# Attention with softmax over heads: four heads at a time, scores computed twice, three batches in flight

### Which function is being tuned?

```python
def _L3_xattn_ref(query, key, value, mask, Wq, bq, Wk, bk, Wv, bv, Wo, bo):
    Q = _split_heads(query @ Wq + bq, B)      # 8 x 16 x 256 x 16
    K = _split_heads(key @ Wk + bk, B)
    V = _split_heads(value @ Wv + bv, B)
    energy = jnp.einsum('bhqd,bhkd->bhqk', Q, K) / scale
    energy = jnp.where(mask == 0, jnp.asarray(NEG_INF, energy.dtype), energy)
    attention = jax.nn.softmax(energy, axis=1)
    x = jnp.einsum('bhqk,bhkd->bhqd', attention, V)
    x = x.transpose(0, 2, 1, 3).reshape(B, -1, D_MODEL)
    return x @ Wo + bo
x = _layernorm(x + _L3_xattn_ref(x, ctx_1024, ctx_1024, mask_Bx1xSxS2_if1, ...), axis=-1)
```

### Which lines change?

The weights of the stage are no longer padded to 32 columns for each head. Q is kept in two copies, each with the rows of every second head set to zero by a scale of 0 or 1, so that a block of 32 rows gives the scores of one head; the scores of four heads are made from four row blocks, each into a bank of its own. Maxima over heads are taken by VectorE straight from PSUM (the first pair of heads is copied by ScalarE). The maximum is split into two bf16 parts; the scores are made a second time, and minus one times each part is added to them in PSUM by a matmul with a negated identity. ScalarE takes exp from PSUM, two heads in one instruction. Subtractions on GpSimd and VectorE are gone, as are the per-head copies. A turn works on three batches: scores of m, exp and sums of m - 1, values of m - 2. PSUM holds three pairs of banks for both kinds of scores and one ring for all projections.

```diff
@@ -2565,6 +2569,11 @@
+HEAD_OPS = [(kind, t) for t in range(4) for kind in ("s", "u")]
+HEAD_PAIRS = dict(zip(HEAD_OPS, [(1, 0), (2, 1), (0, 2), (1, 0), (2, 1), (0, 2), (1, 0), (1, 2)]))
+HEAD_RING = [("xt", -1), ("v", 1), ("y", 3), ("kq0", -1), ("kq1", -1)]
...
+    D, SL, PC, GROUPS, SCALE = 16, 32, 4, 4, 0.25
+    WIDE = QT * S
...
+        minus = sb("minus", [P, P], BF16)
...
+        xb, xt, ct, ctv = sb("xb", [P, QT, DM]), sb("xt", [P, FC, S]), sb("ct", [P, FC, S]), sb("ctv", [P, FC, S])
+        qz, kz = [sb(f"qz{i}", [P, FC, 2, S]) for i in range(2)], [sb(f"kz{i}", [P, FC, S]) for i in range(2)]
+        v = [sb(f"v{i}", [P, QT, HEADS // 2, 3 * D]) for i in range(2)]
+        v_all = [sb(f"v_all{i}", [P, QT, DM]) for i in range(2)]
+        e = [sb(f"e{i}", [P, HEADS, WIDE]) for i in range(2)]
+        top, total_pair, total_new = (st.spare(1, 2, WIDE)[:, 0] for _ in range(3))
+        low, total = sb("low", [P, WIDE]), sb("total", [P, WIDE])
+        high_part, low_part = ([sb(f"{n}{i}", [P, WIDE], BF16) for i in range(2)] for n in ("high_part", "low_part"))
+        unif, share = ([sb(f"{n}{i}", [P, WIDE]) for i in range(2)] for n in ("unif", "share"))
+        ot = sb("ot", [P, FC, S])
         stats, mv, rstd = sb("stats", [P, NT, 6]), sb("mv", [P, NT, 2]), sb("rstd", [P, NT])
+        ring, ps_o = ps("ring", [P, 2, S]), ps("ps_o", [P, FC, S])
+        pairs = [ps(f"pair{i}", [P, 2, WIDE]) for i in range(3)]
...
+        def turns(eng, turn, rounds=2):
+            for m in range(3):
+                turn(m, m % 2)
+            with eng.Fori(0, rounds) as g:
+                for j in range(2):
+                    turn(g * 2 + (3 + j), (3 + j) % 2)
+            for m in range(3 + 2 * rounds, B + 3):
+                turn(m, m % 2)
...
+        def group(m, t, back, lag):
+            if known(m) and not 0 <= (m - back) * GROUPS + t - lag < B * GROUPS:
+                return None
+            at = t - lag
+            n = m - back if at >= 0 else m - (back + 1)
+            return n, at % GROUPS, n * GROUPS + at % GROUPS
...
+            def turn(m, par):
+                if of_batch(m, -2):
+                    pool.wait_ge(done["xt"], m + 2)
+                    bring_x(m + 2)
+                if of_batch(m, 1):
+                    pool.wait_ge(mask_loaded, m * 16)
+                    wait_past(pool, pv_done, (m - 3) * GROUPS + 3)
+                    pool.tensor_scalar(unif[1 - par][:, :].rearrange("p (a b) -> p a b", a=QT), mask_i[:, :, :], 0.0, 1.0 / HEADS,
+                                       ALU.is_equal, ALU.mult)
+                    pool.drain().then_inc(mask_used, 1)
+                    pool.sem_inc(mask_made, 1)
+                if of_batch(m, 0):
+                    wait_past(pool, done["v"], m)
+                    bring_v(m)
+                if of_batch(m, -2):
+                    pool.wait_ge(done["kq"], 2 * (m + 2))
+                    bring_k(m + 2)
...
+            def banks_free(m, op, half):
+                pair, at = HEAD_PAIRS[op][half], HEAD_OPS.index(op)
+                for back in range(1, 4 * len(HEAD_OPS)):
+                    kind, t = HEAD_OPS[(at - back) % len(HEAD_OPS)]
+                    n = m + (at - back) // len(HEAD_OPS) - (kind == "u")
+                    if pair in HEAD_PAIRS[kind, t] and (not known(m) or 0 <= n < B):
+                        break
+                    if known(m) and n < -1:
+                        return
+                half = HEAD_PAIRS[kind, t].index(pair)
+                if kind == "u":
+                    pe.wait_ge(exp_done, (n * GROUPS + t) * 2 + half + 1)
+                elif t == half == 0:
+                    pe.wait_ge(first_taken, n + 1)
+                else:
+                    pe.wait_ge(s_taken, n * 7 + 2 * t + half)
+            def keys(n, c, to):
+                src = core.ctx_t if known(n) and n == 0 else ct
+                for f in range(FC):
+                    pe.matmul(to[:, 0, :], wk[:, f, c * P:(c + 1) * P], src[:, f, 0:S], start=f == 0, stop=f == FC - 1)
+            def queries(c, to):
+                for f in range(FC):
+                    mm = pe.matmul(to[:, 1, :], wq[:, f, c * P:(c + 1) * P], xt[:, f, :], start=f == 0, stop=f == FC - 1)
+                mm.then_inc(done["kq"], 1)
...
+            def project(m, c):
+                ring_free(m, f"kq{c}")
+                if c == 0:
+                    pe.wait_ge(k_brought, m + 1)
+                    pe.wait_ge(taken["xt"], m + 2)
+                keys(m + 1, c, ring)
+                queries(c, ring)
...
+            def output(m):
+                ring_free(m, "y")
+                pe.wait_ge(o_taken, 2 * (m - 2))
+                for i in range(QT):
+                    for c in range(FC):
+                        pe.matmul(ring[:, i, :], ot[:, c, i * P:(i + 1) * P], wo[:, c, :], start=c == 0, stop=False)
+                    mm = pe.matmul(ring[:, i, :], core.ones_row[:, 0:P], bo, start=False, stop=True)
+                mm.then_inc(done["y"], 1)
+            def head_scores(kind, t, par):
+                c, h = t // 2, t % 2
+                for j in range(PC):
+                    rows = slice(j * SL, (j + 1) * SL)
+                    out = pairs[HEAD_PAIRS[kind, t][j // 2]][:, j % 2, :]
+                    for k in range(QT):
+                        mm = pe.matmul(out[:, k * S:(k + 1) * S], kz[par][rows, c, k * P:(k + 1) * P], qz[par][rows, c, h, :],
+                                       start=k == 0 or kind == "s", stop=kind == "s", skip_group_check=kind == "u")
+                return mm
+            def scores(m, par, t):
+                if t % 2 == 0:
+                    pe.wait_ge(taken["kq"], 2 * m + t // 2 + 1)
+                if known(m) and m == 0 and t == 1:
+                    pe.wait_ge(taken["kq"], 2)
+                for half in range(2):
+                    banks_free(m, ("s", t), half)
+                head_scores("s", t, par).then_inc(s_done, 1)
+            def less_top(m, par, t):
+                found = group(m, t, 1, 0)
+                if not found:
+                    return
+                n, _, g = found
+                if t == 0:
+                    pe.wait_ge(parts_ready, n + 1)
+                    if known(n) and n == 0:
+                        pe.wait_ge(consts_ready, 2)
+                for half in range(2):
+                    banks_free(m, ("u", t), half)
+                head_scores("u", t, 1 - par)
+                for half in range(2):
                     for j in range(2):
...
+                        to = pairs[HEAD_PAIRS["u", t][half]][:, j, :]
+                        for part in (high_part, low_part):
+                            mm = pe.matmul(to, minus[:, :], part[1 - par][:, :], start=False, stop=part is low_part,
+                                           skip_group_check=True)
+                    mm.then_inc(u_done, 1)
+            def values(m, par, t):
+                found = group(m, t, 2, 1)
+                if not found:
+                    return
+                n, tt, g = found
+                vp = par if t >= 1 else 1 - par
+                c, h = tt // 2, tt % 2
+                if h == 0:
+                    pe.wait_ge(taken["v"], n + 1)
+                    pe.wait_ge(mask_made, n + 1)
+                    wait_past(pe, o_taken, 2 * n + c)
                     for k in range(QT):
...
+                        pe.matmul(ps_o[:, c, :], v_all[vp][:, k, c * P:(c + 1) * P], unif[vp][:, k * S:(k + 1) * S],
+                                  start=k == 0, stop=False, skip_group_check=True)
+                pe.wait_ge(prob_done, g * 2 + 2)
                 for j in range(PC):
...
                     for k in range(QT):
...
+                        mm = pe.matmul(ps_o[j * SL:(j + 1) * SL, c, :], v[vp][:, k, c * PC + j, h * D:h * D + SL],
+                                       e[vp][:, tt * PC + j, k * S:(k + 1) * S], start=False, stop=h == 1 and k == QT - 1,
+                                       skip_group_check=True)
+            def turn(m, par):
+                for t in range(GROUPS):
+                    less_top(m, par, t)
+                    if t == 0 and of_batch(m, -1):
+                        ring_free(m, "xt")
+                        pe.wait_ge(x_brought, m + 1)
+                        turn_x(xb)
+                    if t == 1 and of_batch(m, 3):
+                        output(m)
+                    if t >= 2 and of_batch(m, -1):
+                        project(m, t - 2)
+                    if t < 3 and of_batch(m, 0):
+                        scores(m, par, t + 1)
+                    if t == 3 and of_batch(m, -1):
+                        scores(m + 1, 1 - par, 0)
+                    values(m, par, t)
+                    if t == 0 and of_batch(m, 1):
+                        project_v(m)
...
+            turn_x(core.x)
+            for c in range(FC):
+                keys(0, c, home[c])
+            pe.wait_ge(taken["xt"], 1)
```

(180 more changed lines are left out.)

238 lines of the change are left out of this document (45 added, 193 removed).

### What did one profiled run look like?

How to read it: one execution, slowest core, us unless ns; L and a number is a source line. 1 busy time by engine, 2 the same in 40 slices (tenths; PEclk the granted TensorE clock), 3 DMA queues, 4 the chain that set the end, 5 groups by cost and what they waited for, 6 DMA issues and landing times. The chain is left out here.

```text
span 3540.9 us, 60049 instructions
## 1 busy us (share of the span) xinstructions
PE 2874.7 (81%) x20602; PEld 2069.9 (58%) x20664; DVE 1954.8 (55%) x5928; ACT 1427.6 (40%) x3306; POOL 459.0 (13%) x415
## 2 busy tenths in 40 slices
PE   6998897795799988965778879827997897789875
PEld 5776564695566665643545656525775665556542
DVE  2555555103255564568876755553223564898974
ACT  5775443021266555531115435412221334555523
POOL 0000111000000001000001021130101201553430
PEclk9999998556899999997889989958999998899985
DMA  2000100131200000010010000000100000000000
GB/s 93 1 0 27 42 18 1 72 143 48 103 1 1 0 1 28 0 37 1 0 41 1 0 9 1 0 32 1 51 26 1 22 0 10 6 3 6 3 1 24
DMA packets 25813, 75.69 MB, mean 21 GB/s; under 512 B 10923, under 2 KB 12210, under 8 KB 20918
## 3 DMA queue, kind: packets, MB, share of 16 engines
q1 hardware_dynamic: 25654, 73.67, 5.7%
HBM read 71.57 MB, written 2.10 MB: 21 GB/s over the span
## 5 line engine op out<-in xcount | busy, mean ns | idle before, releaser
L2546 DVE SCALAR_TENSOR_TENSOR x_res<-l2f_ps_y,l2f_by_e,x_res 128x256 f32<-128x256 f32 x128 | 56.0, 479 | 235.5 <-PE l2f_ps_y L2402 235.5
L2667 POOL TENSOR_TENSOR l3x_e<-l3x_e,l3x_low 128x512 f32<-128x512 f32 x96 | 163.4, 1738 | 138.1 <-DVEq L2856 138.1
L1293 DVE CUSTOM_DVE_ANT_0 l1a_s_sb<-l1a_ps_s,causal 128x128 f32<-128x128 f32 (+1 forms) x256 | 76.0, 353 | 135.2 <-PE l1a_ps_s L1147 135.0
L2735 PE MATMUL l3x_ps_o<-l3x_e,l3x_v 128*32 128x256 f32 x512 | 101.5, 431 | 51.2 <-DVE l3x_e L2829 51.1
L2829 DVE TENSOR_TENSOR l3x_e<-l3x_e,l3x_share 128x512 f32<-128x512 f32 x128 | 140.1, 1150 | 0.8
L2852 DVE TENSOR_TENSOR arena<-l3x_e,arena 128x1024 f32<-128x1024 f32 x96 | 120.2, 1252 | 35.2 <-ACT l3x_e L2792 25.3
L2720 PE MATMUL l3x_ps_s<-l3x_qt,l3x_kt 128*128 128x256 f32 x512 | 120.6, 396 | 5.8 <-ACT l3x_v L2775 5.8
L819 DVE CUSTOM_DVE_ANT_0 l0x_masked<-l0x_pair,l0x_table 128x256 f32<-128x256 f32 x256 | 90.8, 420 | 61.4 <-PE l0x_pair L539 60.9
L819 DVE CUSTOM_DVE_ANT_0 l1x_masked<-l1x_pair,l1x_table 128x256 f32<-128x256 f32 x256 | 90.7, 420 | 59.3 <-PE l1x_pair L539 59.0
L1283 DVE TENSOR_TENSOR l0a_s_sb<-l0a_s_sb,causal 128x512 f32<-128x512 f32 x64 | 44.8, 699 | 135.8 <-ACT l0a_s_sb L1224 135.8
L1238 ACT ACTIVATE l1a_p_sb<-l1a_s_sb,l1a_row_min 128x128 f32<-128x128 f32 (+1 forms) x256 | 112.5, 443 | 0.2
(11 more groups left out here) (728 smaller groups left out, 7263.0 us busy)
## 6 DMA issues: line engine op xcount, KB each, us to landing
l0f_w<-in_l0f_w_first SPq DMA_DIRECT2D x16, 1024.0 KB, 6.6
l0f_w<-in_l0f_w_second SPq DMA_DIRECT2D x8, 1024.0 KB, 5.7
l2f_wd<-in_l2f_wd SPq DMA_DIRECT2D x8, 768.0 KB
arena<-in_l0f_w_slot SPq DMA_DIRECT2D x2, 2048.0 KB, 7.7
arena<-in_l2f_wu SPq DMA_DIRECT2D x4, 682.0 KB
arena<-in_l2a_rpb SPq DMA_DIRECT2D x1, 2144.0 KB
l2a_rpb_t<-in_l2a_rpb_t SPq DMA_DIRECT2D x1, 2144.0 KB, 8.9
x_res<-in_x_tiles SPq DMA_DIRECT2D x1, 2048.0 KB, 7.3
```

The costliest lines, as they stand in the source:

```text
L1293: last = dve.tensor_tensor_reduce(s_sb[t % 2][:, j, cols], ps_s[j][:, cols], core.causal[:, i, 0:KEYS[i]], 1.0, 3e38, ALU.add, ALU.min, ro ...
L2667: pool.tensor_tensor(at, at, low[:, :, :], ALU.subtract).then_inc(sub_done, 1)
L2735: mm = pe.matmul(out[j * SL:(j + 1) * SL, 0, :], v[par][:, k, h, :], e[par][:, h, k, :], start=False, stop=k == QT - 1, skip_group_check=True)
```

### How long did it take before?

| | before |
|---|---|
| time, median of 3 | 3537.04 us (3536.06 to 3547.45) |
| profiled execution, its own time | 3542.63 us |
| profiled execution, span | 3540.9 us |
| TensorE matmul busy | 2874.7 us (81%) |
| VectorE busy | 1954.8 us (55%) |
| ScalarE busy | 1427.6 us (40%) |
| GpSimd busy | 459.0 us (13%) |

### Faster or slower?

Run time went down by 2.3%.

The kernel takes 3456.97 us (3456.71 to 3466.51, median of 4 executions) against 3539.4 us before (3536.06 to 3547.45, four executions; the 3537.04 us above are the median of three of them): 82.4 us less, a ratio of 0.977 with a 95% interval of 0.9746 to 0.9795. Where in the kernel these 9.5 us lie is open; if all of them lay in the changed stage, its turns would be about 1 us shorter in the other executions than they are read here (an estimate, 9.5 us over eight turns).

The account below looks back on a forecast made before the run. VectorE was taken to bound the stage, busy 48.0 of 52 us a batch. Saving 12 us for each of eight batches, 96 us, plus some 8 us from a lighter start, gave about 105 us: 3432 us, between 3408 and 3466 us.

Parts of the forecast that it names:

- VectorE sets the pace before, and its multiplications of 512 columns are stretched: Changed stage, old kernel: VectorE busy 48.0 of 52 us a batch; multiplications 1150 ns for 512 columns, against 1252 for 1024.
- The 45 us of TensorE: Changed stage, old kernel: TensorE taken as busy for 44.9 of the 52 us of a batch.
- A batch before takes 52 us: Changed stage, old kernel: a steady batch takes 52 us, the base from which the gain was counted.
- VectorE costs 36 to 37 us a turn after: Changed stage, new kernel: 27.5 us of 1024-wide passes, reciprocal 3.35 us, about seven half-wide passes at 0.65 us, and statistics.
- TensorE costs about 33 us a turn: New stage: scores 8.8 us, identity products 6.8, values 4.1, projections, output, bias and uniform parts about 13 us.
- A turn takes 40 us: New stage: VectorE and TensorE wait for each other and don't overlap fully, so a turn was estimated at 40 us.
- A third batch in flight costs little in filling: New stage's start and end: one more turn of filling costs little, as first and last turns are part-full.
- A lighter start gives back 8 us: Start of the changed stage: without padded K, some 8 us are given back.
- 96 us: Changed stage: predicted steady-state gain, 12 us for each of eight batches.
- The strongest way to the other side: New stage: three PSUM pairs make four-head steps serial, 55 us a turn, about 3565 us; slower had chance 0.04.

### Why the direction and the size were right, and which terms were not

The main cause of the measured outcome is that the subtraction of the maximum left GpSimd, whose passes had slowed VectorE's own. In the kernel before, VectorE was busy for 49.2 of the 54.1 us of a batch, and 12.8 us of that were its own passes slowed by GpSimd's: a multiplication of 512 columns took 1150 ns on average and 688 ns once GpSimd's twelve subtractions a batch were left out. That edit alone took the kernel before from 3545.5 to 3474.0 us, 71 us, with nothing else of the rewriting; the rewriting gained 82 us. The two can't simply be subtracted: with only that edit a steady batch took 43.3 to 43.9 us and the stage 376.0 us from its first scores to the next stage, with the whole rewriting 44.75 and 387.1 us, and the rewriting makes up for it with 15.9 us at the start. With passes of GpSimd on a tile that nobody reads or waits for, the same kernel took 3527.9 us, so some 54 of the 71 us are the slowing itself; the other 16 or so, the lighter passes of that kernel and the wait of exp for GpSimd, were not told apart. The kernel after does the subtraction on TensorE and keeps VectorE at 34.1 us a turn. It is also less open to GpSimd: with twelve GpSimd passes a turn given back to it VectorE's busy time grew by 4.9 us a turn, where they add 10 us a batch to the kernel before, and the time by some 23 us.

Point by point, for what the prediction said:

- VectorE sets the pace before, and its multiplications of 512 columns are stretched: right. It was busy for 91% of a batch, and with GpSimd's subtractions left out its busy time fell to 36.4 us and a steady batch to 43.3 to 43.9 us. The 45 us of TensorE that stood beside it were in part the same wait: the 64 records of its matmuls with V were busy for 12.3 us a batch, and for 4.5 us in that kernel.
- A batch before takes 52 us: too small. This was the width of a window that I had laid over the trace, and the batches start 54.12 us apart. Eight times 2.1 us, 17 us, were missing from the gain.
- VectorE costs 36 to 37 us a turn after: right to two or three us, 34.1 us measured. There were six half-wide passes and not seven, and the bf16 copy of 512 columns took 0.43 us, below the 0.65 us set for such a pass.
- TensorE costs about 33 us a turn: right, 33.9 us busy in a turn of 42.3 us that ran mostly at full clock (0.92 granted in its mean).
- A turn takes 40 us: the step that failed most, 44.75 us measured, 38 us over eight turns. The 40 us were an estimate of how far the engines overlap, and it was near for a TensorE at full clock: with idle matmuls in its wait, the clock stayed at 1.00 and a turn took 40.6 us. What was left out is that the plan itself makes TensorE wait, and that its clock falls there. At the head of a turn it has nothing to do until VectorE has finished the sum over heads, its reciprocal (3.35 us) and the first multiplications. It waits 5.9 to 6.0 us, and the granted clock falls to 0.50. The work right behind the wait (values, V projection, second scores, products, output projection) is the stretch that VectorE waits for next: 6.3 us in the short turns, 10.4 us in the long ones, 4.2 us at full clock. The fallen clock so costs some 4 us a turn. The trace shows it in the score matmuls of four heads: 2.10 us behind the wait and 1.17 us later. What in the chip sets the clock, and how long a wait must be for it to fall, was not shown.
- A third batch in flight costs little in filling: wrong by 12.7 us. Beyond eight steady turns the stage spends 29.1 us, against 16.4 us before, as part-full turns of 30.6 and 31.7 us and an emptying of 82 us show.
- A lighter start gives back 8 us: right in kind, 15.9 us measured. The stage no longer waits for GpSimd's copies and cleared tiles, nor for sixteen writes of 32 rows into a padded K ahead of the first scores (7.7 us on ScalarE); some 3.4 us of the 15.9 are the first V projection, which only moved behind the first scores and counts in the filling.

So 96 us, plus 17 for the longer batch, less 38 for the slower turn, less 12.7 for filling, give the 62.3 us by which the stage became shorter between its first scores and the next stage; with the 15.9 us won at the start and less 2.1 us lost elsewhere that is the 76.1 us between the spans. The medians lie 82.4 us apart, as the profiled execution of the kernel after was 9.5 us above its median and that of the kernel before 3.2 us. The forecast gain was 105 us and the measured one 82.4 us. That it came so near was in part luck: 25 us too little, for the batch and the start, stood against 51 us too much, for the turn and the filling.

The strongest way to the other side, the steps of a group of four heads one after another in 13 to 14 us and so a turn of 55 us, didn't occur: a turn of four groups took 44.75 us, and TensorE's waits for free banks are small. Over the whole stage it waited 8.1 us for the maxima and 3.6 us for the first copy. The 3565 us given for this way don't follow from its 55 us either: 3 us more for each of eight batches give 3561 us, and 3553 us with the 8 us of a lighter start.

GpSimd's passes did not slow all of VectorE's: with them beside it two multiplications of the new kernel, both inputs in SBUF, took up to 4.33 us instead of 2.35, and the maxima with one input in PSUM 1.23 us as without them. By what means the two engines hinder each other was not shown.

### What carries over to other kernels?

Before sizing a change on a bound engine, compare the same pass with and without GpSimd at work beside it: here leaving GpSimd's subtractions out of the old kernel gained 71 us by itself, against 82 us for the whole rewriting. Take the length of a batch from the distance between two equal instructions, not from a window. When a plan leaves TensorE waiting some us in each turn, price the work behind the wait at the clock granted there (here 0.50 behind waits of 2.86 and 6.00 us, and some 4 us a turn), and put independent work into the wait (here the V projection: a ratio to the kernel before of 0.968 instead of 0.977).

### What did the runs show that was not expected?

- With the V projection moved ahead of the waiting matmuls, TensorE's granted clock was 0.50 behind a wait of only 2.86 us: the matmuls with V of four heads behind it took 1.96 us, against 1.09 us at full clock.
- The same wait of 6 us had two outcomes in turn: in long turns the low clock lasted for some 12 us behind it (0.50 granted from 3167.0 to 3179.2 us), in short ones some 4 us (0.50 from 3124.6 to 3128.0 us, 0.95 from 3128.0 to 3130.0 us; the first four records of the V projection took 1.94 us and the next four 1.13 us, below). The turns alternated by 4 us, as VectorE's wait for the output projection did (10.4 and 6.3 us), and the alternation vanished with the idle matmuls.

```profile
3124.63 1.96 PE L2843 MATMUL l3x_ps_o<-l3x_e,l3x_v 128*32 128x256 f32 x16 [5.86 <-DVE l3x_e L3006]
3126.51 1.94 PE L2772 MATMUL l3x_ring<-arena,l3x_ctv 128*128 128x256 f32 x4
3129.01 1.13 PE L2772 MATMUL l3x_ring<-arena,l3x_ctv 128*128 128x256 f32 x4
```

- Next to GpSimd's passes VectorE's reciprocal stayed at 3.35 us and its maxima from PSUM at 1.23 us, while passes with two SBUF inputs took up to 1.9 times as long (a sum of 1024 columns 2323 ns, at a median of 1225), and up to 2.6 times in the kernel before (a multiplication of 512 columns 673 to 1764 ns).
- Sixteen records of f32 score matmuls of 256 columns in four row blocks take 1.17 us, and eight of full depth 1.99 us. Making the scores twice for all sixteen heads keeps TensorE busy for 9.3 us a turn, less than the 14.8 us that one full-depth pass took before. The products that take the maximum off add 7.6 us (both at full clock), so the new way keeps TensorE busy for some 2 us more in all.
